# Elu sum, residual sum and bias sum of three attention layers moved from VectorE to GpSimd

### What does this kernel compute?

```python
def _gat(x, W, att_src, att_dst, b, src, dst):     # 4 heads of 64; self loops are appended to src, dst
    h = (x @ W).reshape(n, HEADS, HID)
    e = leaky_relu((h * att_src).sum(-1)[src] + (h * att_dst).sum(-1)[dst], 0.2)
    ex = exp(e - segment_max(e, dst)[dst])
    alpha = ex / segment_sum(ex, dst)[dst]
    return segment_sum(h[src] * alpha[:, :, None], dst).reshape(n, 256) + b

def _L1_gnn_ref(x, ...):
    h = elu(_gat(x, W1, ...))                      # elu of l1a, then the product with W2
    return elu(_gat(h, W2, ...))                   # elu of l1b
def _L3_gnn_ref(x, ...):
    h = relu(_layernorm(_gat(x, W1, ...), ln_g, ln_b))   # bias and layer norm of l3a, then the product with W2
    return _gat(h, W2, ...)                        # l3b
x = _layernorm(x + _L0_gnn_ref(x, ...))
x = _layernorm(x + _L1_gnn_ref(x, ...))            # residual sum and layer norm of l1b
x = _layernorm(x + _L2_gnn_ref(x, ...))
x = _layernorm(x + _L3_gnn_ref(x, ...))
```

### Which lines change?

- l1a: ScalarE makes both halves of the elu: relu(1 - x), relu(x - 1), and the exp of minus the first, three operations where there was one. GpSimd adds the two halves in the body's tick; VectorE's elu operation is gone.
- l1b: VectorE keeps the elu; GpSimd adds the residual a tick later, and the statistics follow another tick later. A fifth residual buffer is added; the row buffers stay as many, so they have one tick less of slack.
- l3a: the bias of region 0 is added by GpSimd, a tick after the body; the statistics of all tiles come two ticks after the body.
- GpSimd's node work is put before the gathers of the same tick.

```diff
@@ Nodes.__init__
+        self.pooled = kind in ("l1b", "l3a")
+        if self.pooled:
+            L["add"], L["stats"] = body + 1, body + 2
         if self.norm:
-            L["var"], L["norm"] = body + 1, body + 5
+            stats = L.get("stats", body)
+            L["var"], L["norm"] = stats + 1, stats + 5
...
-        self.ra = last - L["load"] + 2
+        self.ra = last - L["load"] + (1 if kind == "l1b" else 2)
...
-            self.rr = 4
+            self.rr = 5 if self.pooled else 4
@@ gpsimd
+        now = self.tile(tick, "body") if self.kind == "l1a" else None
+        if now:
+            u, region, t = now
+            a = self.a[u % self.ra]
+            pool.wait_ge(self.s_ee, u + 1)
+            pool.tensor_tensor(a[:, :, 0:D], a[:, :, 0:D], self.ee[u % 2][:], ALU.add).then_inc(self.s_u, 1)
+        now = self.tile(tick, "add") if self.pooled else None
+        if now:
+            u, region, t = now
+            a = self.a[u % self.ra]
+            if self.kind == "l1b":
+                pool.wait_ge(self.s_elu, u + 1)
+                pool.wait_ge(self.s_rin[u % self.rr], 16 * (u // self.rr + 1))
+                pool.tensor_tensor(a[:, :, 0:D], a[:, :, 0:D], self.r[u % self.rr][:, :, 0:D], ALU.add).then_inc(self.s_u, 1)
+            elif region == 0:
+                pool.wait_ge(self.s_sum, t + 1)
+                pool.tensor_tensor(a[:, :, 0:D], a[:, :, 0:D], over_columns(S["r_L3_gnn_b1"][:], J), ALU.add).then_inc(self.s_b0, 1)
@@ scalar
-                    act.wait_ge(self.s_u, u - 1)
-                act.activation(self.ee[u % 2][:], a[:, :, 0:D], ACT.Exp, bias=S["minus_one"][:]).then_inc(self.s_ee, 1)
+                    act.wait_ge(self.s_elu if kind == "l1b" else self.s_u, u - 1)
+                if kind == "l1a":
+                    self.cut_lk.link(act.activation(self.ee[u % 2][:], a[:, :, 0:D], ACT.Relu, bias=S["ones"][:, 0:1], scale=-1.0))
+                    self.cut_lk.link(act.activation(a[:, :, 0:D], a[:, :, 0:D], ACT.Relu, bias=S["minus_one"][:]))
+                    self.cut_lk.settle(act)
+                    act.activation(self.ee[u % 2][:], self.ee[u % 2][:], ACT.Exp, scale=-1.0).then_inc(self.s_ee, 1)
+                else:
+                    act.activation(self.ee[u % 2][:], a[:, :, 0:D], ACT.Exp, bias=S["minus_one"][:]).then_inc(self.s_ee, 1)
@@ vector
-        if now and (self.elu or now[1]):
+        if now and (self.kind == "l1b" or not self.elu and now[1]):
             parts.append(self.body(dve, *now))
+        now = self.tile(tick, "stats") if self.pooled else None
+        if now:
+            parts.append(self.pooled_stats(dve, *now))
@@ sum_up
-        if self.elu:
+        if self.elu or self.pooled:
             return
@@ body (l1b)
-            lk.link(elu)
-            yield
-            lk.settle(dve)
...
-            dve.tensor_tensor(a[:, :, 0:D], a[:, :, 0:D], r[:, :, 0:D], ALU.add).then_inc(self.s_u, 1)
+            dve.scalar_tensor_tensor(a[:, :, 0:D], self.ee[u % 2][:], 1.0, a[:, :, 0:D], ALU.min, ALU.max).then_inc(self.s_elu, 1)
+            yield
+            return
+    def pooled_stats(self, dve, u, region, t):
+        if self.kind == "l1b":
+            dve.wait_ge(self.s_u, u + 1)
         else:
+            dve.wait_ge(self.s_b1 if region else self.s_b0, t + 1)
         yield from self.row_stats(dve, u)
@@ layer_phase
             def _(pool):
                 for tick in range(ticks):
+                    nodes.gpsimd(pool, tick)
                     edges.gpsimd(pool, tick)
-                    nodes.gpsimd(pool, tick)
```

More of the change, by code:

```diff
@@ L2020, in __init__ @@
         self.s_u = s.sem("body_ready")
+        self.s_elu = s.sem("elu_ready")
+        self.s_b0 = s.sem("run_rows_biased")
+        self.s_b1 = s.sem("other_rows_biased")
+        self.cut_lk = Links(s.sem("elu_cut_steps"))
         self.s_self = s.sem("self_part_ready")
-        self.body_lk = Links(s.sem("body_steps"))
         if self.gat:
@@ L2356, in sum_up @@
         dve.wait_ge(self.s_sum, t + 1)
[L2357 to L2362, removed]
+        dve.wait_ge(self.s_rin[u % self.rr], 16 * (u // self.rr + 1))
+        dve.tensor_tensor(a[:, :, 0:D], a[:, :, 0:D], self.r[u % self.rr][:, :, 0:D], ALU.add).then_inc(self.s_u, 1)
         yield
@@ L2367, in body @@
     def body(self, dve, u, region, t):
-        S, a, lk, col = self.S, self.a[u % self.ra], self.body_lk, region * C + J * t
+        S, a, col = self.S, self.a[u % self.ra], region * C + J * t
         if self.elu:
[L2370 to L2374, removed]
-            lk.link(elu)
-            yield
-            lk.settle(dve)
             r = self.r[u % self.rr]
@@ L2380, in body @@
             dve.tensor_copy(S["ids"][:, col:col + J], r[:, :, D])
-            dve.tensor_tensor(a[:, :, 0:D], a[:, :, 0:D], r[:, :, 0:D], ALU.add).then_inc(self.s_u, 1)
-        else:
[L2383 to L2391, removed]
+            dve.wait_ge(self.s_ee, u + 1)
+            dve.scalar_tensor_tensor(a[:, :, 0:D], self.ee[u % 2][:], 1.0, a[:, :, 0:D], ALU.min, ALU.max).then_inc(self.s_elu, 1)
+            yield
+            return
+        dve.wait_ge(self.s_in[u % self.ra], self.loaded(u))
+        if self.kind == "l3b":
+            dve.wait_ge(self.s_rin[u % self.rr], 16 * (u // self.rr + 1))
+        for j in range(J):
+            other = S["r_L3_gnn_b1"][:] if self.kind == "l3a" else self.r[u % self.rr][:, j, 0:D]
+            last = dve.scalar_tensor_tensor(a[:, j, 0:D], a[:, j, 0:D], S["loop"][:, col + j:col + j + 1], other, ALU.mult, ALU.add)
+        last.then_inc(self.s_b1 if self.kind == "l3a" else self.s_u, 1)
+        yield
+        if self.kind == "l3a":
+            return
+        dve.wait_ge(self.s_u, u + 1)
+        yield from self.row_stats(dve, u)
+    def pooled_stats(self, dve, u, region, t):
+        if self.kind == "l1b":
+            dve.wait_ge(self.s_u, u + 1)
+        else:
+            dve.wait_ge(self.s_b1 if region else self.s_b0, t + 1)
         yield from self.row_stats(dve, u)
```

### What did one profiled run look like?

The page is one execution under the profiler, slowest core; times in us unless marked ns, Lnnn a source line. Parts: engine busy times, 40 slices in busy tenths (PEclk is TensorE's granted clock), DMA queues, the critical chain, the costliest instruction groups (busy, mean ns, idle before and its releaser), DMA issues. The chain is left out here.

```text
span 7200.5 us, 77291 instructions
## 1 busy us (share of the span) xinstructions
PE 3813.5 (53%) x18205; PEld 2999.5 (42%) x18205; DVE 4901.7 (68%) x15603; ACT 3203.4 (44%) x7082; POOL 4001.3 (56%) x3220
## 2 busy tenths in 40 slices
PE   3678880188858884777400006988884666700000
PEld 1267760177746663555300003547773555600000
DVE  5645556554447775998788887866666888576664
ACT  0033330033325552445254556758884776633333
POOL 5767767677757776332344426611114444278887
PEclk9789995599989997999655558989997888855555
DMA  7844548844449996667577778989995666476665
GB/s 273 304 102 77 78 63 317 297 79 77 77 88 330 344 348 198 241 241 238 190 248 252 264 247 309 380 290 327 333 336 179 220 219 204 165 267 228 228 229 189
DMA packets 646102, 1633.93 MB, mean 227 GB/s; under 512 B 128454, under 2 KB 283878, under 8 KB 630290
## 3 DMA queue, kind: packets, MB, share of 16 engines
q1 hardware_dynamic: 459954, 1234.83, 49.2%
q0 software_dynamic: 185696, 394.18, 20.6%
HBM read 816.50 MB, written 813.62 MB: 226 GB/s over the span
## 5 line engine op out<-in xcount | busy, mean ns | idle before, releaser
L1706 PE MATMUL l_pb<-l_jx,k_ones 128*128 128x128 f32 x26 | 6.1, 399 | 1593.7 <-DVE l_jx L1939 1593.7
L800 POOL DMA_INDIRECT NS<-e_tot,e_idx x392 | 648.5, 1654 | 250.1 <-ACT e_tot L1058 180.0
L2242 ACT ACTIVATE l_z<-l_a,l_nb,l_rs 128x256 f32<-128x256 f32 x1176 | 609.7, 598 | 389.6 <-DMA out_dram<-l_z,k_ids 379.4
L1665 POOL DMA_INDIRECT l_eg<-HBT,k_nsrc x392 | 498.2, 1271 | 385.8 <-DVEq L1884 145.1
L1706 PEld LDWEIGHTS l_pb<-l_jx,k_ones 128*128 128x128 f32 x26 | 5.0, 284 | 1594.4 <-DVE l_jx L1939 1594.4
L934 DVE TENSOR_SCALAR e_eq<-e_pk,z_skey 128x128 f32<-128x128 f32 x588 | 203.9, 347 | 626.4 <-DMA NS<-e_tot,e_idx 597.0
L2129 POOL TENSOR_TENSOR l_rs<-l_ve,k_minus_half 128x8 f32<-128x8 f32 x147 | 261.7, 1781 | 540.5 <-DVE l_ve L2412 247.4
L2164 PE MATMUL l_pm<-k_w_L3b,l_zt 128*128 128x258 f32 x1568 | 406.2, 418 | 219.0 <-ACT l_o L2212 219.0
L2136 POOL DMA_INDIRECT out_dram<-l_z,k_ids x392 | 420.9, 1074 | 119.4 <-issue 109.9
L1201 POOL DMA_INDIRECT XH<-n_o,z_home x392 | 400.1, 1021 | 114.2 <-issue 112.0
L2164 PE MATMUL l_pm<-k_w_L1b,l_zt 128*128 128x264 f32 x1568 | 403.8, 405 | 112.2 <-DVE l_o L2432 109.7
(11 more groups left out here) (379 smaller groups left out, 13069.1 us busy)
## 6 DMA issues: line engine op xcount, KB each, us to landing
NS<-z_zero SPq DMA_DIRECT2D x200, 520.0 KB, 6.2
HBT<-l_o SPq DMA_DIRECT2D x196, 528.0 KB, 4.2
l_a<-HBT SPq DMA_DIRECT2D x196, 528.0 KB, 6.3
GSUMS<-l_erun SPq DMA_DIRECT2D x72, 1056.0 KB, 5.0
l_a<-XH SPq DMA_DIRECT2D x98, 528.0 KB, 6.7
HA<-n_o SPq DMA_DIRECT2D x98, 528.0 KB, 7.9
l_a<-HA SPq DMA_DIRECT2D x98, 528.0 KB, 4.7
n_r<-NS SPq DMA_DIRECT2D x98, 520.0 KB, 8.0
```

The source lines that it names most:

```text
L800: pool.indirect_dma_start(out=nodes, out_offset=bass.IndirectOffsetOnAxis(ap=idx[q % DEEP][:, k:k + 1], axis=0), in_=tot[q % 2][:, k, :], ...
L1665: pool.indirect_dma_start(out=self.g[b % self.ng][:, k, :], out_offset=None, in_=self.table, in_offset=bass.IndirectOffsetOnAxis(ap=self.i ...
L2242: last = act.activation(z[:, j, 0:D], a[:, j, 0:D], ACT.Identity, bias=self.nb[b][:, col:col + 1], scale=self.rs[b][:, col:col + 1])
```

### How fast was the old version?

| | us |
|---|---|
| median of three executions | 7197.59 |
| profiled execution, its own time | 7202.24 |
| span of its profile | 7200.5 |
| VectorE (DVE) busy | 4901.7 (68%) |
| GpSimd (POOL) busy | 4001.3 (56%) |
| TensorE (PE) busy | 3813.5 (53%) |
| ScalarE (ACT) busy | 3203.4 (44%) |

### Faster or slower?

Change in run time: +3.4%.

The changed kernel takes 7447.76 us (median; 7439.89 to 7458.91), the kernel before 7200.12 us in the same comparison: a ratio of 1.0344, 95% interval 1.0332 to 1.0355. It is 248 us slower.

A forecast was written before the change was run, and what follows sets the result against it. VectorE was taken to bound the three layers. From 7198 us, 248 us saved came off, 15 us for later statistics and 115 us given back were added: about 7080 us, 8 times in 10 between 6980 and 7330 us.

The forecast's parts named there:

- The gain of the move without contention: l1a, l1b, l3a: 70 + 119 + 59 = 248 us saved at most, less about 15 us for later statistics.
- The length of a GpSimd sum: l1a, l1b, l3a: about 2.3 us per 1024-column sum, scaled from a 128-column select; 245 sums about 564 us.
- half of the gain as given back there and to waits: GpSimd's sums beside VectorE and gathers behind a sum, in the three layers: 115 us of the gain lost.
- one row: l1b: a two-input VectorE operation kept its usual 0.47 us inside a GpSimd operation; said to hardly show streaming contention.
- the case of full contention: Three layers: two-SBUF-input VectorE instructions contend with GpSimd instructions reading SBUF; this rule got a chance of about one third.
- The rival: Three layers: GpSimd sums hold VectorE's two-input work up throughout, 564 us back against 298 removed; near 7330 us; slower 0.35.
- about 75%: Three layers: the share of the 564 us hold-up expected to be met in practice.
- the prediction's own main sum: Whole kernel: 7198 - 248 + 15 + 115, about 7080 us.

### Why was the prediction wrong?

The change moved 245 sums of 128 x 1024 float32 from VectorE, which bounds the three layers, to GpSimd, and the kernel went from 7200 to 7448 us (ratio 1.0344).

**The main cause.** While a GpSimd sum reads its inputs from SBUF, VectorE does not get through an operation with two inputs in SBUF. 233 of the 245 sums overlap a VectorE operation that was stretched by 0.2 us or more, and what follows on VectorE waits with it. With the sums replaced by GpSimd fills of about the same length, behind the same waits, the changed kernel took 7031.5 us and VectorE was busy 4629.5 us; with the sums, 7447.8 and 5112.9. So the sums' reading costs 483 us of VectorE's time, 84% of the 574 us in which GpSimd is at work on them, and 416 us of the kernel's, 1.7 us a sum. The moved operation itself had taken 1.2 us. In the layers of the residual sum and of the bias sum the kernel lost about as much as VectorE did (195 for 192 us, 102 for 107); in the layer of the elu it lost 118 for 183 us. There ScalarE, busy 514 us, is the busier of the two once nothing holds VectorE up (468 us), and VectorE's idle time took up a part.

**The gain of the move without contention.** The prediction summed 298 us of VectorE's work removed, took 49 us off in l1a because ScalarE gets two more operations per tile there, and 15 us for the later statistics: 233 us. With fills for the sums the gain was 171 us: 50, 74 and 45 us in l1a, l1b and l3a, where 70, 119 and 59 us were booked. VectorE's work does bound these layers, and ScalarE does become the busier engine in l1a (514 us against VectorE's 468, with the fills), as the prediction had it. But the gain was put over a third too high, most of all in l1b. VectorE's busy time fell by 272 us and not by 298, and in l1b its wait for ScalarE's exp grew from 79 to 99 us; the rest of the gap is open.

**The length of a GpSimd sum.** It was put at 2.3 us, 564 us in all, by scaling a select of 128 columns; it measured 2.19 to 2.45 us and 574 us. The number was right, in part by luck: the select has one input and the sum two, and a GpSimd copy of 1024 columns with one input took 1.39 us in the mean, not 2.3.

**The step that failed.** "I book half of the gain as given back there and to waits", 115 us. This term was to cover both the contention ("there") and GpSimd's gathers that stand behind a sum. What is missing from the gain without contention is 62 us (233 less 171), which the 115 us would have covered; the contention itself took 416 us. So the contention was mis-sized and not overlooked: 115 us were booked where 416 us were measured, and the half was not worked out from any row.

**What was read into one row.** A VectorE operation of 0.47 us had run undisturbed within a GpSimd operation of 1.66 us, and the prediction said itself that this hardly shows what two streaming engines do to each other, as that operation reads 8 columns. It gave the case of full contention a chance of one third all the same. Without that row only the arithmetic of this case is left: a sum saves VectorE 1.2 us and can hold it up for 2.3 us, so the move loses as soon as more than half of the sum's length comes back.

**The rival.** The strongest way to slower was named with its mechanism: a GpSimd sum holds VectorE's two-input work up for its whole length, 564 us in all, of which "about 75%" are met. Its cost came out: 75% of 564 us are 423 us, and 416 us were measured, though no row stood behind the 75%. Its time, "near 7330 us", was too low because it took off the whole 298 us of VectorE's work, where the prediction's own main sum had 233 us left and 171 us were measured: 7200 - 171 + 416 gives 7445 us, and 7448 us were measured. The range, up to 7330 us, left no room beyond the rival's own middle value. The Trainium skill, SBUF — State Buffer, section "Who interferes with whom", states the rule: a VectorE instruction with two SBUF inputs contends with a GpSimd instruction that reads SBUF, not with one that only writes it. The runs agree on both halves: 245 GpSimd sums that nobody needs, added to the kernel before, cost 395 us (7593 against 7199), fills in their place 1.6 us (ratio 1.0004, 0.9995 to 1.0014). Copies in their place, which read one input, cost 345 us, so the reader need not have two inputs.

**What stays open.** With the sums issued by VectorE again and the rest of the change kept, the kernel took 7313.5 us, 115 us more than before. In l1a (+93 us) VectorE then waits for three ScalarE operations in a row, 148 us in the layer against 46 before. In l1b (+36 us) its wait for the exp is 22 us longer, and the other 14 us have no explanation. This plays no part in the changed kernel's loss, which turned into a gain of 171 us once GpSimd read nothing. The kernels with the added sums and with the added copies ran once each; their 395 and 345 us are far beyond the spread of the kernel before (7192 to 7212 us in 13 executions).

### What carries over to other kernels?

An operation moved from a busy VectorE to GpSimd is not free because GpSimd has room: if VectorE's stream is mostly operations with two SBUF inputs, most of the GpSimd duration comes back to it (84% of it in VectorE's busy time here, 72% in the kernel's), so compare that duration (2.2 to 2.4 us here) with what is taken off (1.2 us), and not with GpSimd's idle share. Beside GpSimd's sums, VectorE's row statistics (one input) and its operation with an input in PSUM ran at full speed, and GpSimd's fills cost the kernel no measurable time (7200.4 against 7198.7 us). When an engine's busy time per instruction rises, it may be waiting inside its instructions: compare an untouched operation's mean, and its maximum against its median, before and after.

### What did the runs show of the hardware that had not been expected?

- The wait is hidden in the instruction: a VectorE operation on 32 columns is recorded with 2.52 us, and the view of VectorE's waits names no GpSimd sum. Only the durations show it.
- The recorded start does not tell who wins. A part product that started 0.63 us ahead of the sum took 3.91 us and did its work after it; a VectorE product that started 0.50 us ahead of another sum kept its 1.21 us, and the sum took 2.93 us. In both, one did nearly all its work after the other's end. The Trainium skill, SBUF — State Buffer, section "SBUF: two separate sides", says that whichever starts first gets the port pair that VectorE and GpSimd share for the whole instruction; the second case agrees, and the first does not by the recorded starts.
- The tensor-scalar of the variance, one SBUF input of 8 columns, was held up too, to 2.10 us at most (0.16 as a rule) beside the sums. Where fills were added to the kernel before, it reached 1.55 us, ending with the first of two fills, so GpSimd's writing is not wholly without effect; it just cost nothing that the time shows. One row statistic of that kernel took 1.49 us instead of 0.41: it is recorded 0.07 us behind that same tensor-scalar and ended with it, so a long duration can also be a wait for the operation ahead.
